# RWKV-6 attention and a ternary feed-forward layer on 8 cores: VectorE's order of delta, w mix and masks within a tile

**Trace summary.** One profiled execution on the slowest core, in us unless ns is written; L12 is line 12 of the kernel. 1 busy time (PEld: TensorE's weight loads), 2 busy tenths in 40 slices (PEclk: granted clock), 3 DMA queues, 4 the chain that ended last, 5 costly groups with the idle time before them and its releaser, 6 DMA issues.

```text
span 2494.8 us, 43162 instructions; the slowest of 8 cores (2468.6 to 2494.8 us)
## 1 busy us (share of the span) xinstructions
PE 2189.4 (88%) x15620; PEld 1164.4 (47%) x15746; DVE 1539.2 (62%) x2740; ACT 956.9 (38%) x1534; POOL 173.8 (7%) x304
## 2 busy tenths in 40 slices
PE   3588888877888777848999999999999999999998
PEld 1355555554555554524444444444444444444443
DVE  4678888777878888855545454545454545454542
ACT  3266666656666666632212121212121212121210
POOL 1011111101122222210000000000000000000000
PEclk9789999999898888968999999999999999999999
DMA  9866776655667655582222222222222222222221
GB/s 187 171 178 171 198 193 197 189 163 116 168 179 192 173 170 175 170 278 92 56 61 53 63 52 63 51 59 56 57 57 57 58 58 57 58 57 54 61 58 44
DMA packets 300769, 284.07 MB, mean 114 GB/s; under 512 B 240912, under 2 KB 245264, under 8 KB 300560
## 3 DMA queue, kind: packets, MB, share of 16 engines
q1 hardware_dynamic: 262992, 155.46, 25.6%
q0 software_dynamic: 37568, 125.85, 17.7%
HBM read 184.79 MB, written 46.14 MB: 93 GB/s over the span
## 4 chain that ended last, share of the span: by engine, by line
PE 60%; DVE 11%; DMA 9%; issue 7%; ACT 5%; DVEq 3%; SPq 2%; ACTq 2%; POOL 0%; POOLq 0%
PE ps L1228 28%; PE ps L1239 18%; PE ps L974 4%; PE ps L989 4%; DMA x<-x 3%; SPq L266 2%; DVE mix L666 2%; DVE bst L633 1%; PE ps L1030 1%; ACTq L469 1%; DMA stg<-wdt 1%; PE ps L1140 1%; PE ps L1009 1%; PE ps L1058 1%; DVEq L634 1%
## 5 line engine op out<-in xcount | busy, mean ns | idle before, releaser
L552 ACT ACTIVATE sil<-ps,dqg 128x512 f32<-128x512 f32 x256 | 174.0, 687 | 886.2 <-PE ps L1228 883.8
L1228 PE MATMUL ps<-wg_s,hqT 128*128 128x512 fp8e4 x2048 | 483.9, 379 | 5.0 <-DVE gu L907 2.5
L1228 PE MATMUL ps<-wu_s,hqT 128*128 128x512 fp8e4 x2048 | 483.9, 379 | 0.0
L1239 PE MATMUL ps<-wd_s,gqT 128*128 128x512 fp8e4 x2048 | 448.6, 380 | 7.0 <-DMA gqT<-gqb 7.0
L907 DVE SCALAR_TENSOR_TENSOR gu<-ps,dqu,sil 128x512 f32<-128x512 f32 x256 | 191.8, 749 | 307.7 <-PE ps L1228 226.5
L1239 PEld LDWEIGHTS ps<-wd_s,gqT 128*128 128x128 bf16 x2048 | 200.5, 98 | 250.0 <-issue 9.3
L1228 PEld LDWEIGHTS ps<-wg_s,hqT 128*128 128x128 bf16 x2048 | 199.0, 98 | 250.9 <-issue 13.5
L1228 PEld LDWEIGHTS ps<-wu_s,hqT 128*128 128x128 bf16 x2048 | 200.1, 98 | 241.9
L974 PE MATMUL ps<-Ww,mix 128*128 128x512 bf16 x482 | 151.9, 472 | 135.1 <-DVE sf L748 92.1
L666 DVE SCALAR_TENSOR_TENSOR mix<-dx,cf_s,xT 128x256 bf16<-128x256 bf16 x512 | 213.8, 478 | 2.3 <-issue 0.2
L934 DVE SCALAR_TENSOR_TENSOR x<-ps,dqd,x 128x1024 f32<-128x1024 f32 x32 | 41.1, 1283 | 247.8 <-PE ps L1239 247.8
(11 more groups left out here) (109 smaller groups left out, 2617.4 us busy)
## 6 DMA issues: line engine op xcount, KB each, us to landing
stg<-wgt POOLq DMA_DIRECT2D x64, 512.0 KB, 6.0
stg<-wut POOLq DMA_DIRECT2D x64, 512.0 KB, 6.2
stg<-wdt POOLq DMA_DIRECT2D x64, 512.0 KB, 5.3
xin<-x SPq DMA_DIRECT2D x32, 512.0 KB, 6.8
xres<-x SPq DMA_DIRECT2D x32, 512.0 KB, 7.5
x<-xres SPq DMA_DIRECT2D x32, 512.0 KB, 3.4
x<-x SPq DMA_DIRECT2D x32, 512.0 KB, 5.2
out<-x SPq DMA_DIRECT2D x32, 512.0 KB, 3.2
```

The source lines that it names most:

```text
L552: sc.activation(sil[fc % 2][:], bank(fc % 2), AF.Silu, scale=dqg[:, g % 2:g % 2 + 1]).then_inc(s_sil, 1)
L1228: i = t.matmul(bank(b), hqT[g % 2][:, kc, :], w[:, kc, fc * 512:(fc + 1) * 512], start=(kc == 0), stop=(kc == 7))
L1239: i = t.matmul(bank(4 + hf), gqT[:, kc, :], wd[:, kc, hf * 512:(hf + 1) * 512], start=(kc == 0), stop=(kc == 31))
```

**Timings so far.**

| what | us |
|---|---|
| time, median of 3 runs | 2506.67 (2504.65 to 2545.91) |
| the profiled execution | 2496.36, span 2494.8 |
| PE busy in the span | 2189.4 (88%) |
| DVE busy in the span | 1539.2 (62%) |
| DVE busy in 530 to 549 us (second half of a `part_b`) | 18.44 of 19.00 |
| PE busy in the same stretch | 7.77 of 19.00, granted clock 0.83 |
| PE waits for the mask before the w projection, 140 to 1080 us | 92.1 in 13 waits, the longest 8.7 |
| one delta; one of the eight pieces of a mix | 1.24; 0.478 |
| a w unit of eight matmuls, the third one of a summing tile | 1.90 |

**Computes.**

```python
def attn(x):                                  # x: layer norm of the input, 2048 x 1024
    x_prev = shift(x)                         # one token back
    xr, xk, xv, xw = (tm_i * x + (1 - tm_i) * x_prev for i in "rkvw")
    r = sigmoid(xr @ W_r.T); k = xk @ W_k.T; v = xv @ W_v.T
    w = -softplus(-(xw @ W_w.T)) - 1e-4
    def step(s, r_t, k_t, v_t, w_t):          # 16 heads of 64
        bonus = exp(u + k_t)[:, None] * v_t[None, :]
        o_t = r_t @ (s + bonus)
        return exp(w_t)[:, None] * s + k_t[:, None] * v_t[None, :], o_t
    o = norm_per_head(scan(step)) * r
    return o @ W_o.T
x = x + attn(layernorm(x))
x = x + ffn(layernorm(x))                     # weights rounded to -1, 0, 1; activations to 8 bits
```

**Modification.** In `part_b`, VectorE's list gets another order. Delta and the first half of the next tile's w mix stand ahead of the fourth k pair; the second half of that mix stands behind the first mask, and the second mask comes right after it, ahead of `times_b` and the layer-norm statistics. One `q_chunk` moves from behind the fourth k pair to behind `times_b`, and one from behind delta and mix to the end of the list, after the last output addition.

```diff
                 if m < NT:
                     q_chunk(n)
-                    for p in range(1, 4):
-                        ak_pair(m, p)
-                        q_chunk(n)
+                    ak_pair(m, 1)
+                    q_chunk(n)
+                    ak_pair(m, 2)
+                    q_chunk(n)
+                    if m + 1 < NT:
+                        delta(m + 1)
+                        mix("w", m + 1, 0, 4)
+                    ak_pair(m, 3)
                     factors()
                     state(m, 0)
                     b_copy(m)
                     mask(m, 0)
+                    if m + 1 < NT:
+                        mix("w", m + 1, 4, 8)
+                    mask(m, 1)
                     times_b(m)
-                    if n < 0:
-                        mask(m, 1)
+                    q_chunk(n)
                     if m + 2 < NT:
                         ln_stats(m + 2)
-                    q_chunk(n)
-                    if m + 1 < NT:
-                        delta(m + 1)
-                        mix("w", m + 1, 0, 8)
                     q_chunk(n)
                     if m + 2 < NT:
                         ln_nb(m + 2)
                 if n >= 0:
-                    if m < NT:
-                        mask(m, 1)
                     for u in range(4):
                         o_add(n, u)
                         if m + 1 < NT:
                             mix("r", m + 1, 2 * u, 2 * u + 2)
-                        if u < 3:
-                            q_chunk(n)
+                        q_chunk(n)
```

**After the run.** New time over old: 1.016, so slower.

The changed kernel takes 2535.95 us (median of 4 runs, 2534.0 to 2568.24) against 2505.66 us for the kernel before, which is 30 us more. The ratio of the means is 1.016, with a 95% interval of 1.0091 to 1.023; one run of 2568.24 us weighs in it, and by the medians it is 1.012.

The account below looks back on a forecast made before the run. VectorE was taken to set the pace; about +1 us in seven summing and -0.5 us in eight quantizing tiles, together +3 us, plus something for the next risk, gave 2509 us, range 2488 to 2538.

Parts of the forecast that it names:

- +1 us and -0.5 us: Predicted change per tile: about +1 us in each of seven summing tiles, about -0.5 us in each of eight quantizing tiles.
- TensorE's idle time moves: Summing tile: idle time moves from the first w unit to the state product; slow clock makes product and third w unit 1.7 us dearer.
- waits about 0.5 us at the second mask instead: Quantizing tile: VectorE waits about 0.5 us at the second mask, as two output units lie between the masks on TensorE.
- strongest way to slower: Fourth k pair about 2.5 us later, TensorE's clock falls, output units slow, VectorE stands: 3.5 us in 15 tiles, 2560 us.
- loses its 1.76 us wait for a store in part: Quantizing tile: part of VectorE's 1.76 us wait for a store goes, within a sum of about -0.5 us.
- almost without a gap: From a tile's k pairs to its next state, VectorE was said to run almost without a gap, setting the pace.
- 0.8 us is all that can be gained: State's second product: it began 0.8 us after VectorE's state scaling, so no more than that could be gained there.

**Why the prediction was wrong.**

The forecast was 2509 us, a rise of 3 us. The kernel took 2535.95 us, 30 us more than before. Numbers per tile are means of the eight cores unless they are called a single tile's or the slowest core's.

**The main cause is the early second mask.** With the mask alone put back to just ahead of the output additions, and all else of the change kept, the kernel took 2488.71 us: 47 us less, and faster than the kernel before. With the mask alone moved early in the kernel before, it took 1.0108 times as long. The rest of the change is no loss: with the mask and one quantizing chunk put back, it took 2487.98 us. The change thus holds a gain of 12 to 18 us (by the ratios or by the medians) and a loss of 47 us.

**Where the loss stands.** VectorE's busy time in a tile did not change (50.2 us in a tile that sums weights, 56.6 us in one that quantizes them), so the loss is waits of VectorE. A summing tile got 2.0 us longer: 2.07 us of standing at the second mask and 1.11 us more of waiting for `rstd`, a result at the end of the state's chain, less 1.40 us of waits for chunk loads, with smaller ones besides. A quantizing tile got 3.4 us longer: 1.61 us at the mask, 2.27 us at the stores and 0.57 us for `rstd`, less 1.06 us of waiting for ScalarE's chunk. The prediction had +1 us and -0.5 us. The step that failed is the quantizing tile, which it had getting shorter, and in both kinds of tile the standing at the mask.

**Right: TensorE's idle time moves.** The prediction said that the first w unit would stop waiting, that the next stop is the state scaling at the end of VectorE's unchanged list, and that the idle time and the slow clock would then fall on the state product and the third w unit, at a net cost of about 1 us in a summing tile. The trace shows it: in one tile 5.62 us of idle time ahead of the product, where 4.75 us stood ahead of the first w unit before. The stretch from the first to the fourth state scaling of a summing tile took 15.86 us against 14.67 (slowest core), and TensorE's granted clock in it fell from 0.99 to 0.83. With the fourth k pair back ahead of delta and the mix, and the mask early, the stretch stayed at 15.87 us, and in one tile the w unit behind the product took 3.60 us instead of 1.90. The Trainium skill, page "TensorE: Matmul & The Clock Gate", Part 1, says that "the default state is throttled, and activity releases the throttle"; the trace agrees, with a mean granted clock of 0.83 where the idle time is one piece ahead of the product and 0.99 with the mask put back. In a quantizing tile the two idle times merged, as forecast: 14.56 us in one tile, against 8.72 and 5.68.

**Wrong: VectorE "waits about 0.5 us at the second mask instead".** The step said that two output units lie between the two masks on TensorE, and so the wait in a quantizing tile is 0.5 us; for a summing tile it had none. On the slowest core VectorE waited 2.07 us in a summing and 1.34 us in a quantizing tile. The fourth k pair comes later, TensorE idles 2.5 to 2.9 us for it, and the pair of output units then takes up to 5.3 us instead of 3.62. In the three quantizing tiles in which the pair still took 3.61 us, the wait was 0.56 to 0.57 us, as forecast; in the other four it was 1.66 to 2.13 us. The prediction named this as its strongest way to slower, at 3.5 us a tile, and left it out of its sum. With the fourth k pair back ahead of delta and the mix, the wait was zero and the kernel took 2516.69 us, so the wait and its late pair are worth 19 of the 47 us.

**Wrong: VectorE "loses its 1.76 us wait for a store in part".** That wait was read from one tile. On that core it stood in two of seven quantizing tiles, with 0.31 us in a third, 0.54 us a tile on average, and it rose to 3.74 us after the change on the slowest core (0.32 to 2.59 us on the mean). The new order of the chunks does not do that by itself: alone on the kernel before it raised the store waits to 1.05 us, took 1.06 us off the wait for ScalarE's chunk, and left the time at 0.998. With the mask put back the store waits are still 1.76 us. Putting one chunk back took nearly all of the store waits away, and brought 17 us with the mask early and nothing with it late; the 17 us come from the mask, where the chunk shortens the wait, since 2.02 us for ScalarE's chunk came back for 2.18 us at the stores.

**Missed: VectorE did not run "almost without a gap".** The prediction read this from a stretch in which no weight chunk was left to be summed behind the fourth k pair. In a summing tile of the kernel before VectorE waited 1.43 us for the load of the weight chunk behind the fourth k pair. The sum had no term for it. After the change the wait was 0.03 us, and moving the chunks alone took it away as well (0.06 us). With the mask put back a summing tile takes 59.4 us instead of 61.3, and 1.4 of these 1.9 us are this wait. The prediction's "0.8 us is all that can be gained" at the product was no bad bound: with mask and chunk put back, the stretch got 0.6 us shorter, on average and on the slowest core.

What stays open: why a store lands later for VectorE with the mask early (2.59 us with it, 3.17 us with the k pair first, 1.76 us with the mask late), and why the cores differ so in their waits for stores (1.47 to 3.74 us a quantizing tile after the change). The 28 us between the kernel with the k pair first and the one with the mask late are 1.30 us for `rstd` and 0.39 us for the k pairs' input from ScalarE in each summing tile and 1.41 us at the stores in each quantizing tile, which is about 23 us; as the two kernels differ in the place of the k pair as well, no run says which of the two places each of these belongs to.

**What to carry to other kernels.**

When an operation moves to an earlier place in an engine's list, ask first whether its input is there yet: an engine that runs in order stands still, here for 2.07 us a summing tile, while at the old place it had other work. Then ask what the operation covered where it stood, since the work behind it comes earlier and can run into waits of its own: with the mask gone from there, the wait for ScalarE's chunk rose from 2.38 to 3.35 us a quantizing tile. An earlier release that only gathers TensorE's idle time into one piece ahead of the critical product was a loss here, because the product and the unit behind it then ran at the slow clock. And when the engine that sets the pace keeps its busy time, add up its waits tile by tile and on all cores: the slowest core alone showed two values that no other core had.

**What the runs showed of the hardware.**

Idle time of TensorE is not worth the same in every place. In one summing tile with the mask put back, 2.38 us and 0.84 us of idle time left the w unit (1.89 us) and the product (0.38 us) behind them at full speed, while one piece of 5.62 or 6.29 us was followed by a product of 0.58 us instead of 0.38 and, behind 6.29 us, a w unit of 3.60 us instead of 1.90. In the changed kernel 2.54 us of idle time ahead of the first scores, followed by short 64x64 and 128x2 matmuls, came before output units of 5.3 us a pair instead of 3.62, at a granted clock of 0.68. It was not so every time: in three of seven quantizing tiles 2.93 us of idle time in the same place was followed by a pair of 3.61 us, at a granted clock of 1.00.
